# Front stage of a two-layer kernel: where VectorE does the routing, how tokens are buffered, and the order of SyncE's transfers

### What is the reference?

```python
x = x + attn(layernorm(x), Wq, Wk, Wv, Wo, norm_w)      # 8 heads of 16, causal, linear
# mixture of experts; hb = layernorm(x)
scores = sigmoid(hb @ gate_w.T)
sfc = scores + gate_bias                                # 16 experts in 4 groups
g_scores = top_k(sfc.reshape(n, 4, 4), 2)[0].sum(-1)    # two groups are kept
masked = where(emask > 0, sfc, -inf)
topk_idx = top_k(masked, 4)                             # four experts of them
topk_w = take(scores, topk_idx); topk_w = topk_w / (topk_w.sum(-1) + 1e-20) * 2.5
y = einsum('nei,ne,ehi->nh', silu(hb @ Wg) * (hb @ Wu), cw, Wd) + shared(hb)
out = hb + y                                            # added to the x above
```

### What does the change do?

The token buffer has three slots instead of two. SyncE issues the load of sequence n + 2 at the start of iteration n, in front of the routing's store, and the spread weights `cws` in front of the output's store. On VectorE the routing is taken apart: `group_scores` after `take(1)`, `group_mask` after `take(2)`, `order` behind the last mask, `rank` after `pair(6)`, `weights` after `pair(7)`. The statistics of the next sequence's tokens move from after `take(1)` to after `take(2)`, and the scaling to `h` from there to after `mask(3)`.

```diff
--- before.py
+++ after.py
@@ -82,7 +82,7 @@
         wkv = sb("wkv", [P, 2 * P])
         wo = sb("wo", [P, P])
         nw = sb("nw", [P, HD])
-        xt = sb("xt", [P, 2, NC, D])
+        xt = sb("xt", [P, 3, NC, D])
         h = sb("h", [P, NC, D])
         hT = sb("hT", [P, SEQ])
         qT = sb("qT", [P, 2, SEQ])
@@ -194,7 +194,7 @@
             sp.dma_start(wkv[:, P:2 * P], wv_t).then_inc(sem("weights"), 16)
 
             def load(p, n):
-                sp.dma_start(xt[:, n % 2, :, :], load_seq(x_in, 2 * p + n)).then_inc(sem(f"x_loaded{n % 2}"), 16)
+                sp.dma_start(xt[:, n % 3, :, :], load_seq(x_in, 2 * p + n)).then_inc(sem(f"x_loaded{n % 3}"), 16)
 
             load(0, 0)
             load(0, 1)
@@ -212,13 +212,13 @@
             def iteration(p, q):
                 i = 2 * p + q
                 n, k, m = q, q - 1, q - 2
+                if have(p, n) and have(p, n + 2):
+                    hold(sem("x1_ready"), i)
+                    load(p, n + 2)
                 if have(p, k):
                     hold(sem("cwT_ready"), i)
                     hold(sem(f"cw_loaded{k % 2}"), 32 * (turns(p, k) - 1))
                     sp.dma_start(cw_rows[k % 2, :, :], cwT[:, :]).then_inc(sem("cw_stored"), 16)
-                if have(p, m):
-                    hold(sem("x_used"), i - 1)
-                    sp.dma_start(load_seq(x_out, i - 2), xo[:, :, :]).then_inc(sem("stored"), 16)
                 if have(p, k):
                     hold(sem("cw_stored"), 16 * i)
                     if have(p, m - 1):
@@ -227,9 +227,9 @@
                         sp.dma_start(cws[64 * a:64 * a + 64, k % 2, :, :],
                                      cw_rows[k % 2, :, :].rearrange("(b a) t -> a b t", a=2)[a, :, :].partition_broadcast(64))\
                           .then_inc(sem(f"cw_loaded{k % 2}"), 16)
-                if have(p, n) and have(p, n + 2):
-                    hold(sem("x1_ready"), i + 1)
-                    load(p, n + 2)
+                if have(p, m):
+                    hold(sem("x_used"), i - 1)
+                    sp.dma_start(load_seq(x_out, i - 2), xo[:, :, :]).then_inc(sem("stored"), 16)
 
             steps(sp, iteration)
             sp.wait_ge(sem("stored"), 16 * NSEQ)
@@ -658,24 +658,30 @@
                     link(dve.tensor_tensor(xh[:, k % 2, :, :], x1[:, :, :], bh[:, :, :], ALU.add))
                 pair(2)
                 take(1)
-                if then:
-                    dve.wait_ge(sem(f"x_loaded{(n + 1) % 2}"), 16 * turns(p, n + 1))
-                    sums(xt[:, (n + 1) % 2, :, :], st, mv, ve, sem("var_ready"))
+                if past:
+                    group_scores()
                 pair(3)
                 mask(2)
-                if past:
-                    group_scores()
                 pair(4)
                 take(2)
                 if then:
-                    dve.wait_ge(sem("rstd_ready"), i + 2)
-                    scaled(h, xt[:, (n + 1) % 2, :, :], mv, rstd).then_inc(sem("h_ready"), 1)
+                    dve.wait_ge(sem(f"x_loaded{(n + 1) % 3}"), 16 * ((n + 1) // 3 + 1))
+                    sums(xt[:, (n + 1) % 3, :, :], st, mv, ve, sem("var_ready"))
+                if past:
+                    group_mask()
                 pair(5)
                 mask(3)
+                if then:
+                    dve.wait_ge(sem("rstd_ready"), i + 2)
+                    scaled(h, xt[:, (n + 1) % 3, :, :], mv, rstd).then_inc(sem("h_ready"), 1)
                 if past:
-                    group_mask()
+                    link(order(egt, eeq, sfm, E, range(NC)))
                 pair(6)
+                if past:
+                    rank(egt, eeq, before_e, E, erank[:, :])
                 pair(7)
+                if past:
+                    weights()
                 if now:
                     dve.wait_ge(sem("o_tokens"), i + 1)
                     link(dve.tensor_copy(by_parity(dn[:, :]), tokens()[:, :, :, HD]))
@@ -693,10 +699,6 @@
                     link(dve.tensor_reduce(var[:, :], sq[:, :, :], AX_X, ALU.add))
                     dve.tensor_scalar(var[:, :], var[:, :], 1.0 / HD, 1e-5, ALU.mult, ALU.add)\
                        .then_inc(sem("hvar_ready"), 1)
-                if past:
-                    link(order(egt, eeq, sfm, E, range(NC)))
-                    rank(egt, eeq, before_e, E, erank[:, :])
-                    weights()
                 if now:
                     dve.wait_ge(sem("rms_ready"), i + 1)
                     link(dve.tensor_tensor(on[:, :, :], on[:, :, :],
@@ -711,7 +713,7 @@
                        .then_inc(sem("x_used"), 1)
                 if now:
                     dve.wait_ge(sem("mixed"), i + 1)
-                    dve.tensor_tensor(x1[:, :, :], xt[:, n % 2, :, :], turned[:, :].rearrange("p (c d) -> p c d", c=NC), ALU.add)\
+                    dve.tensor_tensor(x1[:, :, :], xt[:, n % 3, :, :], turned[:, :].rearrange("p (c d) -> p c d", c=NC), ALU.add)\
                        .then_inc(sem("x1_ready"), 1)
                 made[part] += links[0]
```

### Where does the old version spend its time?

One profiled execution on the slowest core, in us unless ns is written; L12 is line 12 of the kernel. 1 busy time (PEld: TensorE's weight loads), 2 busy tenths in 40 slices (PEclk: granted clock), 3 DMA queues, 4 the chain that ended last, 5 costly groups with the idle time before them and its releaser, 6 DMA issues. The chain is left out here.

```text
span 4197.6 us, 156831 instructions
## 1 busy us (share of the span) xinstructions
PE 3467.9 (83%) x66853; PEld 2441.8 (58%) x66853; DVE 2966.9 (71%) x5705; ACT 1958.9 (47%) x3831; POOL 1730.6 (41%) x2586
## 2 busy tenths in 40 slices
PE   5888888865379999999999999999999994888860
PEld 3555555535257766676676667666776664555530
DVE  4677767634368778787787788777787652688848
ACT  1322222215255555555555555555555442577740
POOL 1333333321045655566555555565566552000001
PEclk8999999985589999999999999999999896899965
DMA  0222222226222222222222222222222222011115
GB/s 28 50 52 51 52 52 51 50 59 90 76 42 55 54 53 46 55 55 51 55 54 55 50 55 55 51 55 47 54 51 54 52 37 62 19 27 32 26 25 155
DMA packets 690117, 219.67 MB, mean 52 GB/s; under 512 B 532176, under 2 KB 663192, under 8 KB 689048
## 3 DMA queue, kind: packets, MB, share of 16 engines
q1 hardware_dynamic: 689432, 209.65, 25.0%
HBM read 155.16 MB, written 54.29 MB: 50 GB/s over the span
## 5 line engine op out<-in xcount | busy, mean ns | idle before, releaser
L1580 PE MATMUL d_pa<-d_wv,d_hs 128*128 128x512 f32 x1024 | 515.0, 638 | 6.7 <-issue 4.5
L1807 DVE SCALAR_TENSOR_TENSOR d_acc<-d_pa,d_cq,d_acc 128x512 f32<-128x512 f32 x576 | 431.4, 749 | 39.1 <-ACT d_acc L1407 23.4
L1384 POOL TENSOR_TENSOR d_prod<-d_ablk,d_tblk 128x15 f32<-128x15 f32 (+7 forms) x960 | 342.3, 357 | 212.3 <-DMA d_ablk<-a_blocks 140.6
L1388 POOL TENSOR_TENSOR d_tblk<-d_tblk,d_prod 128x28 f32<-128x28 f32 (+7 forms) x896 | 352.0, 393 | 70.2
L1374 POOL TENSOR_TENSOR d_f<-d_ms,d_mhalf 128x16 f32<-128x16 f32 x64 | 240.1, 3752 | 316.5 <-DVE d_ms L1861 316.5
L1369 POOL TENSOR_TENSOR d_dd<-d_dd,d_allowed 128x1024 f32<-128x1024 f32 x64 | 151.2, 2362 | 400.1 <-DVE d_dd L1840 400.1
L1555 PE MATMUL d_pa<-d_hq,d_wqk 128*128 128x259 f32 x768 | 228.2, 421 | 83.6 <-DVE d_acc L1807 58.8
L1580 PEld LDWEIGHTS d_pa<-d_wv,d_hs 128*128 128x128 f32 x1024 | 188.7, 199 | 183.9 <-issue 174.6
L1407 ACT ACTIVATE d_acc<-d_pa,d_cq 128x512 f32<-128x512 f32 x192 | 131.9, 687 | 337.3 <-PE d_pa L1555 335.7
L266 POOL TENSOR_TENSOR a_act<-a_act,a_cws 128x512 f32<-128x512 f32 x128 | 160.4, 1267 | 276.0 <-DMA a_cws<-cw_rows 169.4
L1807 DVE SCALAR_TENSOR_TENSOR d_acc<-d_pc,d_cq,d_acc 128x512 f32<-128x512 f32 x192 | 144.2, 751 | 100.7 <-ACT d_acc L1407 96.2
(11 more groups left out here) (382 smaller groups left out, 8560.8 us busy)
## 6 DMA issues: line engine op xcount, KB each, us to landing
a_cws<-cw_rows SPq DMA_DIRECT2D x32, 1024.0 KB, 10.4
d_dd<-running SPq DMA_DIRECT2D x128, 256.0 KB, 4.2
d_hs<-h_t SPq DMA_DIRECT2D x512, 32.0 KB, 2.6
t_blocks<-d_tblk SPq DMA_DIRECT2D x128, 128.0 KB, 1.7
a_blocks<-d_at SPq DMA_DIRECT2D x512, 16.0 KB, 1.8
d_ablk<-a_blocks SPq DMA_DIRECT2D x64, 128.0 KB
d_tt<-t_blocks SPq DMA_DIRECT2D x512, 16.0 KB
d_ti<-t_blocks SPq DMA_DIRECT2D x384, 16.0 KB, 1.9
```

The source lines that it names most:

```text
L1384: link(pool.tensor_tensor(prod[:, 0:n, 0:s + 1], ablk[:, s, s + 1:SB].unsqueeze(2).to_broadcast([P, n, s + 1]), tblk[:, 0, s, 0:s + 1].uns ...
L1388: link(pool.tensor_tensor(tblk[:, 0, s + 1:SB, 0:s + 1], tblk[:, 0, s + 1:SB, 0:s + 1], prod[:, 0:n, 0:s + 1], ALU.subtract))
L1580: last = pe.matmul(pa[:, B + m, :], hs[:, u % 2, t, :], wv[:, t, cols(m)], start=(t == 0), stop=(t == TAPS - 1))
L1807: last = dve.scalar_tensor_tensor(out=own, in0=raw(e)[:, :, t:t + QT], scalar=cq[:, t, col:col + 1], in1=own, op0=ALU.mult, op1=ALU.add)
```

### How fast was the old version?

| what | value |
|---|---|
| time before, median of 3 runs | 4216.17 us (4210.02 to 4225.95) |
| profiled execution: its own time, its span | 4199.57 us, 4197.6 us |
| busy share of the span: TensorE (PE), its weight loads (PEld) | 83%, 58% |
| busy share: VectorE (DVE), ScalarE (ACT), GpSimd (POOL) | 71%, 47%, 41% |
| front stage: first and last store of its output issued | 160.14 us, 922.19 us |
| ten sequences in it, by the store of `cwT` | 205.53 us to 733.97 us, 52.8 us each |
| stretch 200 to 772 us: PE busy, DVE busy, granted TensorE clock | 477.85 us, 396.90 us, 0.93 |

### Faster or slower?

New time over old: 1.0048, so close to no change.

| | before | after |
|---|---|---|
| median | 4215.96 us (11 runs) | 4236.41 us (11 runs) |
| ratio after / before | | 1.0048 (95% interval 1.0034 to 1.0063) |
| profiled execution: its own time, its span | 4199.57, 4197.6 us | 4238.87, 4237.0 us |
| last `xo` of the front stage computed at | 921.4 us | 943.2 us |
| per sequence, ten sequences between stores of `cwT` | 52.84 us | 53.96 us |

The kernel became slower by 0.5%, and the front stage accounts for it: its last output is computed 21.8 us later, against 20.5 us between the medians. The two profiled executions are 39.3 us apart; the other 17.5 us lie behind the front stage, in code that the change doesn't touch, and are left out of the account.

The account below looks back on a forecast made before the run. TensorE and VectorE were taken to hold each other up in turn in the front stage. Per sequence +2.8 - 4.0 - 1.2 = -2.4 us, -34 us over 14 sequences, with 4 us at the end: 4216 - 38 = 4178 us, range 4145 to 4214.

Parts of the forecast that it names:

- The early token load takes 3.3 us off each sequence: Front stage, experts' section: loading tokens a sequence ahead removes VectorE's wait for them, 3.3 us per sequence.
- The second half of the routing is 8.2 us of VectorE work wherever it stands: Experts' section: this routing work, moved in front of the last expert product, adds 8.2 us of VectorE work per sequence.
- its terms (+8.2 - 2.1 - 4.0 - 1.2): Per sequence: 8.2 us moved work, less 2.1 absorbed VectorE waits, 4.0 TensorE wait for routing weights, 1.2 slow down product.
- The group steps and the later statistics need no price: Experts' section: the forecast sum gave no term to moving the group steps and the next sequence's statistics.
- The slow stretch of TensorE, 1.2 us, goes with the wait for the routing weights: Behind the experts: the down product, 3.40 us after the wait against 2.17 later, gets 1.2 us shorter per sequence.
- The forecast's own counter-case: Experts' section bound by VectorE, TensorE waits 8 us, slower down products: +1.5 us per sequence, 4237 us; chance of slower 0.07.
- The spread weights in front of the output's store repay about 4 us at the end: Last sequence: spread weights leave before the output store, saving some 4 us, a guess.

### Why was the prediction wrong?

The forecast was 4178 us, faster by 0.9%; the kernel took 4236.41 us and was slower by 0.5%.

**Main cause.** VectorE's steps came to run beside GpSimd's multiplications of the expert products, some because they were moved and some because late statistics moved the multiplications. There the steps that grew waited for a multiplication to end. Five VectorE instructions per sequence grew by 0.7 to 1.1 us (a step on 128 x 64 elements from 0.225 to 1.286 us, one on 128 x 1024 from 1.225 to 2.180 us), all in front of a pair that TensorE waits for. With GpSimd's multiplication cut to 16 of 512 columns in both kernels, the change shortens a sequence by 2.3 us (50.15 to 47.83); with the full multiplication it lengthens it by 1.1 us (52.84 to 53.96). So the full multiplication turns a gain into a loss, and is worth 3.4 us per sequence between the two orders. The small multiplication also shortens GpSimd's own work, so the pair is not a pure measurement of the overlap; but in the changed kernel the down products waited for VectorE's last pair (23.2 us in 11 sequences) and not for GpSimd. In the whole kernel the small pair is 17.9 us apart where the forecast had 38 us, so the overlap needn't be the whole of the miss.

**Which piece cost what.** Four kernels add the pieces one by one. The transfers alone take 49.46 us per sequence (ratio to the kernel before 0.9879); with the second half of the routing moved as well it is 51.31 us (0.9975); with the group steps and the scaling moved too, 51.56 us (0.9974); and with the statistics late, which is the full change, 53.96 us (1.0048). So the second half cost 1.9 us, the group steps 0.2 us and the late statistics 2.4 us. The prices depend on the order: with group steps and statistics moved first, these cost 3.8 us and the second half only 0.7 us. Of the 4.5 us in all, TensorE's busy time grew by 1.6 us (slower products) and its idle time by 2.9 us.

**Step by step.**

- *The early token load takes 3.3 us off each sequence.* Right. With the transfers alone a sequence took 49.46 us instead of 52.84, and the kernel 4179.03 us beside 4229.11 us (ratio 0.9879). These 50 us are what the forecast had for the transfers, 14 sequences of 3.3 us and 4 us at the end.
- *The second half of the routing is 8.2 us of VectorE work wherever it stands.* The term of 8.2 us was mis-sized. Put on top of the transfers alone, that half cost 1.9 us per sequence, where its terms (+8.2 - 2.1 - 4.0 - 1.2) gave 0.9. Its steps take 2.0 us longer in the new place: 0.95 us at L609, an addition on 128 x 1024 elements in the rank, and 1.06 us at L637, a product on 128 x 64 elements in the weights.
- *The group steps and the later statistics need no price.* This is the step that failed most: the sum had no term for them. The changed kernel without the second half's move took 53.26 us per sequence, 3.8 us more than the transfers alone, and gave back the whole gain (ratio 0.9995). Late statistics hold GpSimd's root back, its weightings queue behind the root and then run in a row beside the group masking, which takes 5.0 us there (726.20 to 731.23 us) instead of 2.5 us (713.91 to 716.42 us in the kernel before). With the statistics alone put back the sequence fell from 53.96 to 51.56 us and the masking was short again, so the cost lies in the late statistics and hardly in the places of the group steps.
- *The slow stretch of TensorE, 1.2 us, goes with the wait for the routing weights.* The wait went, but TensorE now waited 2.42 us for the last pair, and the first down part took 3.87 us. It waited 3.39 us for the pair of block 5 as well, and between 732 and 735 us the granted clock was 0.50, the lower of its two levels (1.2 GHz). TensorE's busy time per sequence shows the price of all slow stretches: 43.1 us with the transfers alone, 45.3 us with the group steps and statistics moved, 44.7 us as changed, and 41.3 us as changed with the small multiplication. The forecast's own counter-case had the right shape (the experts' section bound by VectorE, TensorE waiting 8 us per sequence instead of 4, slower products) and the right time, 4237 us, but a chance of only 0.07. TensorE did wait 8.6 us per sequence for pairs. That the time fits to the microsecond is luck in part, since the case had no reason for VectorE's steps to get longer and no term for the statistics. No run held the clock fixed, so how much the slow stretches also lengthened the waits is open.
- *The spread weights in front of the output's store repay about 4 us at the end.* About right, the 4 us being a guess; it is inside the 50 us of the transfers and not measured by itself. In the last sequence SyncE issued the loads of `cws` 1.7 us after the store of `cwT` instead of 6.3 us (834.49 and 836.21 us with the transfers alone, 881.24 and 887.57 us before), GpSimd's wait for them fell from 31.4 to 25.4 us, and from that store to the last `xo` it took 33.2 instead of 40.2 us.

The rows before the change held the warning. The waits said that TensorE depends on every pair, and the timeline said where GpSimd works. The second half of the routing did run beside GpSimd in its old place too, but beside a different instruction. Timeline of the kernel before:

```profile
724.24 5.54 POOL L284 TENSOR_TENSOR a_rms<-a_var,a_mhalf 128x32 f32<-128x32 f32 x1 [3.72 <-DVE a_var L694]
...
726.93 1.23 DVE L607 TENSOR_TENSOR a_eeq<-a_eeq,a_before_e 128x1024 f32<-128x1024 f32 x1
...
728.19 1.23 DVE L609 TENSOR_TENSOR a_egt<-a_egt,a_eeq 128x1024 f32<-128x1024 f32 x1
```

Beside GpSimd's power at L284, 5.54 us long, L609 takes 1.23 us, the same as beside the small multiplication (1.226 us); beside the full multiplication it takes 2.18 us.

The Trainium skill, page "SBUF — State Buffer", section "Who interferes with whom", states the rule: VectorE and GpSimd share a port pair that is locked for a whole instruction, for VectorE instructions with two inputs in SBUF (against a GpSimd instruction that reads SBUF) and for `tensor_scalar` in its two-port mode, and "the other **fully blocks**". The multiplications agree: in the kernel with the transfers and the second half, L637 began 0.06 us behind a weighting and ended 0.08 us after it, with 0.22 us of work of its own. The reduction at 727.52 us, a kind that the page exempts, began beside a weighting and took 0.22 us, as in every kernel (220 ns). So did the masks, which read one input from PSUM, keep their time: the one at 731.87 us ran beside the weighting at 732.03 us and took 1.22 us (1218 and 1221 ns on average before and after). The power does not agree with a lock for a whole instruction: it reads SBUF and lasts 5.54 us, and of what ran beside it only the comparison at its start got longer, by 0.07 us (L603 at 724.41 us, 0.48 us instead of 0.41). The measurement decides.

### What carries over to other kernels?

Before moving an instruction, look up what the other engine does in the new place: a duration holds only beside the same neighbours, and a 0.2 us step beside a 1.3 us GpSimd multiplication can cost 1.3 us. Price every moved piece, also those that seem to be shuffled for order's sake; here a block of 1.5 us of statistics, which another engine's queue waits for, decided 2.4 us per sequence. Where a change has independent parts, measure them singly: the transfers alone were 1.2% faster, and the rest gave all of it back and more.

### What did the runs show of the hardware?

- A GpSimd multiplication of 128 x 512 and a VectorE instruction with two SBUF inputs exclude each other in both directions. In the changed kernel the multiplication at 737.63 us took 2.19 us instead of 1.27 while VectorE's L607 ran, and then L609 took 2.19 us instead of 1.23.
- GpSimd's power on 128 x 32 elements, 5.54 us, hardly lengthened the VectorE instructions with two SBUF inputs beside it (in the kernel before L607 and L609 took 1.23 us each, and the comparison at its start 0.48 instead of 0.41 us).
- Very small VectorE instructions pay most for their size: a `tensor_scalar` on 128 x 16 went from 0.17 to 1.19 us beside three multiplications in a row.
- In the changed kernel TensorE's waits of 3.39 and 2.42 us were followed by products at about half speed (granted clock 0.50 from 732 to 735 us and 0.60 from 748.0 to 752.3 us, against 1.00 from 720 to 728 us); waits of 1.46 and 2.07 us between them were followed by the usual 1.10 us for two products. The length of a wait alone does not decide it. In the changed kernel with the small weighting, waits of 2.73 us at 620 and 668 us were followed by products at full speed, and one of the same length before 715.91 us by two at full speed and then by transposes of 1.91 instead of 1.04 us, at a granted clock of 0.50.
